# Order of the first stage of a conditioned transformer layer: normalising and turning one super-tile ahead, and the order of the first loads

## What was changed

While a super-tile is projected, VectorE works on the next one in six pieces, one behind each of the groups 0 to 5; TensorE turns the next super-tile between groups 7 and 8 of this one; ScalarE copies the turned banks to `xT` as the last group of this super-tile lets go of each part of it. The store of `xm` of the next super-tile is issued ahead of group 8. The loads of `x` and of the mask are issued apart. At the start the load of `W_ada` is issued first, on ScalarE's queue, followed by `x`; the small vectors that the angles need are four loads instead of ten and have a semaphore of their own; `Wq` is loaded into a buffer of its own; super-tile 0 is normalised ahead of the modulation, and only the modulation of batch 0 stands ahead of its scale and shift.

```diff
# VectorE
+            def normalise(v, piece):
+                if piece == 0:   # bn_stats x4
+                if piece == 1:   # bn_aggr x4, then var_ready
+                if piece == 2:   # wait for std, reciprocal
+                if piece == 3:
+                    if not first_tile(v):
+                        dve.wait_ge(xt_psum, v * DB + 4)
+                        dve.wait_ge(xm_stored, v * 16)
+                    ...          # subtract and multiply x4, then x_used
+                if piece == 4:   # times scale x4
+                if piece == 5:   # plus shift x4, then xm_ready
...
                     for g in range(NG):
                         ...
+                    if g < 6 and not last_tile(u):
+                        normalise(u + 1, g)
# TensorE
                 for g in range(NG):
+                    if g == TURN_AFTER and not last_tile(u):      # TURN_AFTER = 8
+                        turn(u + 1)
                     pe.wait_ge(proj_used, u * NG + g + 1)
                     for c in range(DB):
+                        if g == 0:
+                            pe.wait_ge(xt_ready, u * DB + c + 1)
                         ...
+                        if g == NG - 1 and c < DB - 1:
+                            last.then_inc(xt_free, 1)
# ScalarE
+            def copy_turned(v):
+                for c in range(DB):
+                    act.wait_ge(xt_psum, v * DB + c + 1 + 4)
+                    if not first_tile(v):
+                        if c < DB - 1:
+                            act.wait_ge(xt_free, (v - 1) * (DB - 1) + c + 1)
+                        else:
+                            act.wait_ge(proj_ready, v * NG)
+                    nc.scalar.copy(xT[:, c, :], bankT[c][:]).then_inc(xt_ready, 1)
             def tile(u):
+                penalty(u, 0), penalty(u, 1), spread(u + 1), penalty(u, 2), penalty(u, 3)
+                load_mask(u + 1)
+                act.wait_ge(x_used, u + 2)
+                load_x(u + 2)
+                copy_turned(u + 1)
# SyncE
                 for g in range(NG):
+                    if g == TURN_AFTER and not last_tile(u):
+                        store_xm(u + 1)
# start: order of the loads
-  SyncE: freqs, timestep, 8 x theta/phi, b_ada, bk, bq, bv, W_ada, Wk, Wq, Wv;  ScalarE: x, mask
+  SyncE: freqs, timestep, theta, phi, Wk, b_ada, bk, bq, Wq, Wv, bv;  ScalarE: W_ada, x, later the mask
-            dve.wait_ge(small_in, 14 * 16)
+            dve.wait_ge(angles_in, 4 * 16)
# start: TensorE
-  modulation of both batches, bias turn, wait for all weights, loop
+  modulation(0), bias turn, modulation(1), turn(0), wait for the weights, loop
```

More of the change, by code:

```diff
@@ L104, in phase_a @@
         xT = sb("xT", [P, DB, TOK])
+        wq_loaded = sb("wq_loaded", [P, DB, D])
         mask_in = sb("mask_in", [P, QT, S], U8)
@@ L115, in phase_a @@
         by_dim_ready = sem("by_dim_ready")
-        small_in = sem("small_in")
+        angles_in = sem("angles_in")
+        bias_ld = sem("bias_ld")
+        b_ada_in = sem("b_ada_in")
+        bv_in = sem("bv_in")
         w_ada_in = sem("w_ada_in")
-        w_in = sem("w_in")
+        wk_in, wq_in, wv_in = sem("wk_in"), sem("wq_in"), sem("wv_in")
         a_chain = sem("a_chain")
@@ L133, in phase_a @@
         xt_ready = sem("xt_ready")
+        xt_free = sem("xt_free")
         proj_ready = sem("proj_ready")
@@ L144, in phase_a, with first_tile, last_tile @@
         STORES = 2 * 64 + 16
+        TURN_AFTER = 8
+        LN_LINKS, PART_LINKS = 4, 2 * DB
         def by_dim(columns):
             return columns.rearrange("p (h d) -> p d h", d=DH)
+        def first_tile(u):
+            return isinstance(u, int) and u == 0
+        def last_tile(u):
+            return isinstance(u, int) and u == NU - 1
         block = ctx.enter_context(nc.Block())
@@ L161, in _ @@
         def _(sp):
[L162 to L177, removed]
+            def row(v, n):
+                return v.rearrange("(o n) -> o n", o=1).to_broadcast([P, n])
@@ new lines, in _ @@
+            sp.dma_start(freq[:], freqs.rearrange("(c p) -> p c", p=P), allow_slow_non_contiguous=True).then_inc(angles_in, 16)
+            sp.dma_start(t_int[:], row(timestep, B)).then_inc(angles_in, 16)
+            sp.dma_start(angle[:, 8:10], row(theta, B)).then_inc(angles_in, 16)
+            sp.dma_start(angle[:, 10:12], row(phi, B)).then_inc(angles_in, 16)
+            sp.dma_start(v_out[:], Wk.rearrange("(c p) n -> p c n", p=P)).then_inc(wk_in, 16)
+            sp.dma_start(b_ada_all[:], row(b_ada, 2 * D)).then_inc(b_ada_in, 16)
@@ new lines, in _ @@
+            sp.dma_start(bias_in[:, 0, :], bk.rearrange("(c p) -> p c", p=P), allow_slow_non_contiguous=True).then_inc(bias_ld, 16)
+            sp.dma_start(bias_in[:, 1, :], bq.rearrange("(c p) -> p c", p=P), allow_slow_non_contiguous=True).then_inc(bias_ld, 16)
+            sp.dma_start(wq_loaded[:], Wq.rearrange("(c p) n -> p c n", p=P)).then_inc(wq_in, 16)
+            sp.dma_start(wv[:], Wv.rearrange("(c p) n -> p c n", p=P)).then_inc(wv_in, 16)
+            sp.dma_start(bv_all[:], row(bv, D)).then_inc(bv_in, 16)
@@ L180, in _ @@
                 sp.sem_inc(stored[i], 16)
[L181 to L205, removed]
@@ new lines, in store_xm, with tile @@
+            def store_xm(v):
+                sp.wait_ge(xm_ready, v + 1)
+                sp.dma_start(xm_scratch[bass.ds(v, 1)].rearrange("u p n -> (u p) n"),
+                             xm[:].rearrange("p t n -> p (t n)")).then_inc(xm_stored, 16)
+            def tile(u):
+                b, s = u // NS, u % NS
+                for g in range(NG):
+                    if g == 6:
+                        sp.wait_ge(pen_ready, u * QT + QT)
+                        sp.dma_start(pen_scratch[bass.ds(u, 1)].rearrange("u p n -> (u p) n"),
+                                     pen[:].rearrange("p t n -> p (t n)")).then_inc(pen_stored, 16)
+                    if g == TURN_AFTER and not last_tile(u):
+                        store_xm(u + 1)
+                    if g < 2 * DB:
+                        sp.wait_ge(staged, u * 2 * DB + g + 1)
+                    else:
+                        sp.wait_ge(proj_used, u * NG + g + 5)
+                    i = g % 4
+                    if g < 2 * DB:
+                        to = k_rows if g < DB else q_rows
+                        parts = (part_hi, part_lo, part_lo, part_hi) if g < DB else (part_hi, part_lo, part_hi, part_lo)
+                        for n, part in enumerate(parts):
+                            sp.dma_start(to[bass.ds(b * DB + i, 1), n * P:(n + 1) * P, bass.ds(s * TOK, TOK)].rearrange("o r n -> (o r) n"),
+                                         part[:, i, :].bitcast(F32)).then_inc(stored[i], 16)
+                    else:
+                        sp.dma_start(v_heads[bass.ds(b * H, H), :, bass.ds((s * QT + i) * DH, DH)].rearrange("h p d -> p h d"),
+                                     v_out[:, i, :].rearrange("p (h d) -> p h d", h=H)).then_inc(stored[i], 16)
@@ L206, in _ @@
+            store_xm(0)
+            with sp.Fori(0, NU - 1) as u:
+                tile(u)
+            tile(NU - 1)
             for i in range(4):
                 sp.wait_ge(stored[i], 16 + NU * STORES)
-            sp.wait_ge(xm_stored, 16 + NU * 16)
+            sp.wait_ge(xm_stored, NU * 16)
             sp.wait_ge(pen_stored, 16 + NU * 16)
@@ L212, in _, with load_x, load_mask, permute @@
         def _(act):
-            def load_tile(u):
-                act.dma_start(xin[:].rearrange("p t n -> p t n"),
-                              x[bass.ds(u, 1)].rearrange("u (t p) n -> p (u t) n", p=P)).then_inc(x_in, 16)
+            def load_x(u):
+                act.dma_start(xin[:], x[bass.ds(u, 1)].rearrange("u (t p) n -> p (u t) n", p=P)).then_inc(x_in, 16)
+            def load_mask(u):
                 act.dma_start(mask_in[:], mask[bass.ds(u, 1)].rearrange("u (t p) n -> p (u t) n", p=P)).then_inc(mask_ld, 16)
-            load_tile(0)
+            def permute(w, loaded):
+                nc.scalar.copy(w[:].rearrange("p c (i d h) -> p (c i) d h", d=DH, h=4),
+                               loaded.rearrange("p c (i h d) -> p (c i) d h", d=DH, h=4)).then_inc(by_dim_ready, 1)
+            def spread(v):
+                act.wait_ge(var_ready, v + 1)
+                nc.scalar.activation(std[:], mean_var[:, :, 1], ACT.Sqrt, bias=eps_a[:]).then_inc(std_ready, 1)
+            def copy_turned(v):
[4 more added lines that the diff above has]
+                            act.wait_ge(xt_free, (v - 1) * (DB - 1) + c + 1)
+                        else:
+                            act.wait_ge(proj_ready, v * NG)
+                    nc.scalar.copy(xT[:, c, :], bankT[c][:]).then_inc(xt_ready, 1)
+            def penalty(u, t):
+                if t == 0:
+                    act.wait_ge(mask_ld, u * 16 + 16)
+                    act.wait_ge(pen_stored, u * 16 + 16)
```

(170 more changed lines are left out.)

## What the kernel has to compute

```python
# x: (2, 2048, 512) float32; 16 heads of 32; feed-forward width 2048
def layer(src, src_mask, timestep, attention_bias, ...):
    emb = silu(sin_emb(timestep)) @ W_ada + b_ada            # W_ada: (512, 1024)
    scale, shift = split(emb[:, None, :], 2, axis=-1)
    x = ln(src) * (1.0 + scale) + shift
    q, k, v = heads(x @ Wq + bq), heads(x @ Wk + bk), heads(x @ Wv + bv)
    scores = einsum('bhqd,bhkd->bhqk', q / sqrt(32), k) + attention_bias
    probs = softmax(where(src_mask, -inf, scores))
    ctx = merge_heads(einsum('bhqk,bhkd->bhqd', probs, v))
    x = x + (ctx @ Wo + bo)
    h = ln(x) * g2 + beta2
    return x + (gelu2(h @ W1 + b1) @ W2 + b2)
# then pairs of elements of each row are rotated by angles theta and phi (one of each per batch)
```

## Where the time went without the edit

| what | value |
|---|---|
| time, median of 3 runs | 3677.97 us |
| profiled execution, own time | 3678.13 us |
| profiled execution, span | 3676.1 us |
| mean granted TensorE clock | 0.972 |
| PE busy | 3436.5 us (93%) |
| DVE busy | 2488.7 us (68%) |
| ACT busy | 1893.6 us (52%) |
| POOL busy | 2077.3 us (57%) |
| HBM traffic | 246 GB/s over the span |
| transposes of stage B (L655): count, busy | 8192, 1091.8 us |
| first instruction of stage B on DVE starts at | 508.22 us |

### Profiler output for the unedited kernel

The page is one execution under the profiler, slowest core; times in us unless marked ns, Lnnn a source line. Parts: engine busy times, 40 slices in busy tenths (PEclk is TensorE's granted clock), DMA queues, the critical chain, the costliest instruction groups (busy, mean ns, idle before and its releaser), DMA issues. The chain is left out here.

```text
span 3676.1 us, 61259 instructions
## 1 busy us (share of the span) xinstructions
PE 3436.5 (93%) x18338; PEld 1956.3 (53%) x18338; DVE 2488.7 (68%) x4176; ACT 1893.6 (52%) x2544; POOL 2077.3 (57%) x642
## 2 busy tenths in 40 slices
PE   6787779999999999999999999998499999999997
PEld 2333336666666666666666666665244444444443
DVE  3444449999999999999999999997333424434332
ACT  2212228888888888888888888886111111111110
POOL 0000039999999999899999899996112202201100
PEclk9898889999999999999999999999799999999999
DMA  6787789999999999999999999996612202201100
GB/s 235 231 262 249 242 311 373 349 344 347 352 394 348 352 344 351 374 367 350 343 348 350 394 348 350 349 346 218 181 42 69 69 0 68 68 19 49 46 12 12
DMA packets 291097, 906.13 MB, mean 246 GB/s; under 512 B 94208, under 2 KB 94208, under 8 KB 214272
## 3 DMA queue, kind: packets, MB, share of 16 engines
q1 hardware_dynamic: 238976, 805.14, 61.4%
q10 hardware_dynamic: 49536, 92.29, 7.3%
q0 software_dynamic: 2560, 8.39, 0.6%
HBM read 763.12 MB, written 142.61 MB: 246 GB/s over the span
## 5 line engine op out<-in xcount | busy, mean ns | idle before, releaser
L478 POOL TENSOR_TENSOR ring<-ring,penb 128x1856 f32<-128x1856 f32 x512 | 1904.0, 3756 | 629.3 <-DMA penb<-pen_scratch 543.6
L574 ACT ACTIVATE ring<-ring,low 128x2048 f32<-128x2048 f32 x512 | 1028.7, 2009 | 317.4 <-DVE low L542 317.4
L655 PEld LDWEIGHTS b_T<-ident,ring 128*128 128x128 f32 x8192 | 890.4, 141 | 429.7 <-DVE probT L526 426.6
L655 PE MATMUL b_T<-ident,ring 128*128 128x128 f32 x8192 | 1091.8, 276 | 2.6 <-DVE probT L526 2.6
L542 DVE CUSTOM_DVE_ANT_0 ring<-scores,ring 128x1024 f32<-128x1024 f32 x512 | 627.2, 1225 | 176.8 <-PE scores L621 154.8
L526 DVE COPY probT<-b_T 128x512 f32<-128x512 f32 x1024 | 702.6, 686 | 4.9 <-PE b_T L655 4.8
L542 DVE CUSTOM_DVE_ANT_0 ring<-scores,ring,low_part 128x1024 f32<-128x1024 f32 x512 | 652.8, 1275 | 0.4
L621 PE MATMUL scores<-keys,queries 128*128 (+1 forms) x2048 | 621.7, 425 | 21.0 <-DMA queries<-q_rows 16.6
L678 PE MATMUL bank_ctx<-probT,values 128*32 128x512 f32 x4096 | 544.9, 604 | 0.0
L584 ACT COPY probT<-b_T 128x512 f32<-128x512 f32 x1024 | 538.0, 575 | 3.0 <-PE b_T L655 3.0
L845 POOL TENSOR_TENSOR y_out<-rot_a,rot_b 128x512 f32<-128x512 f32 x32 | 41.6, 1299 | 785.9 <-DVE rot_b L1003 785.9
(11 more groups left out here) (101 smaller groups left out, 1940.2 us busy)
## 6 DMA issues: line engine op xcount, KB each, us to landing
ring<-in_fside_Bx16xSxS SPq DMA_DIRECT2D x512, 1024.0 KB, 7.5
keys<-k_rows SPq DMA_DIRECT2D x64, 1024.0 KB, 8.6
values<-v_heads ACTq DMA_DIRECT2D x128, 256.0 KB, 5.3
queries<-q_rows SPq DMA_DIRECT2D x128, 256.0 KB, 8.0
ctx_scratch<-ctxp ACTq DMA_DIRECT2D x128, 256.0 KB, 6.6
parts<-ctx_scratch SPq DMA_DIRECT2D x128, 256.0 KB, 4.9
k_rows<-part_hi SPq DMA_DIRECT2D x64, 256.0 KB, 2.9
k_rows<-part_lo SPq DMA_DIRECT2D x64, 256.0 KB, 2.9
```

The source lines that it names most:

```text
L478: nc.gpsimd.tensor_tensor(ring[:, j, 0:POOL_MASKED], ring[:, j, 0:POOL_MASKED], penb[:, j, 0:POOL_MASKED], ALU.add).then_inc(masked, 1)
L574: nc.scalar.activation(ring[:, k, :], ring[:, k, :], ACT.Exp, bias=low[:, k:k + 1], scale=-1.0, accum_out=column(sums_all, trip, k)).then_ ...
L655: last = nc.tensor.transpose(turn_bank(slot, n)[:, c * P:(c + 1) * P], ring[:, slot, at:at + P], ident[:])
```

## A guess before measuring

The prediction took transfers as the new limit, at about 46 us per super-tile: some 78 us less over seven super-tiles plus 18 us at the start, in all 96 us, hence 3582 us, between 3560 and 3608 us 8 times in 10.

## Measured

Change in run time: -3.4%.

| | before | after |
|---|---|---|
| time, median | 3677.98 us (4 runs, 3676.59 to 3678.41) | 3552.77 us (4 runs, 3551.07 to 3554.42) |
| span of the profiled execution | 3676.1 us | 3552.1 us |
| mean granted TensorE clock | 0.972 | 0.984 |
| first projection starts | 55.35 us | 35.24 us |
| period, k projection to k projection (mean of 7) | 57.82 us | 43.07 us |

The changed kernel is faster: ratio 0.966, 95% interval 0.9643 to 0.9677.

What follows compares the result with a forecast made beforehand.

Steps and rivals of the forecast that it cites:

- TensorE waits for the normalising in a serial loop, and the change hides it: Stage A: TensorE waits 11.65 us for VectorE's normalising and 0.75 us for the copy; both get hidden under the projection.
- The turn should run at full clock, about 2.1 us: Stage A's turn, 3.67 us before: 16 transposes at stage B's 0.133 us each take about 2.1 us.
- Transfers are the new limit, at about 46 us per super-tile: Stage A: DMA engines, busy 45 us per super-tile, set the period; 11 us less over seven super-tiles, some 78 us.
- TensorE alone would need some 44 us, and the time would be 3566 us: Stage A, alternative case: TensorE stays the limit at 44 us per super-tile, giving about 3566 us; no separate chance.
- The start: Before the first projection: angles about 8 us earlier, normalising off the path 10 to 12 us; 18 us less in all.
- SyncE's queue holding the xm store and making the kernel slower: Stage A: xm store and normalising held behind q stores, period about 3 us longer, some 3682 us; slower: chance 0.02.

## Looking back

### Why the forecast was too high: the transfers were sized by their busy share

The main cause of the outcome: normalising the next super-tile while this one is projected takes away TensorE's wait of 11.7 us in each of seven periods (81.9 us in the trace of before) and, with it, a fall of the clock. With this undone and only the new start and the new waits kept, the kernel took 3649.6 us; with it, 3552.8 us. That is 96.8 of the 125 us: 81.4 us of waiting, by the trace of the kernel without it, and some 15 us of clock. The rest is about 20 us at the start, 6 us in the periods, which the trace puts down to copies waited for one quarter at a time, and some 2 us at the end of the stage, to which the forecast gave no term and where the last k projection of before had taken 15.85 instead of 13.90 us.

- **"TensorE waits for the normalising in a serial loop, and the change hides it": right.** The period from one super-tile to the next fell from 57.82 to 43.07 us. Nothing came back as another wait of TensorE before the last turns; stages B and C changed by 1 us.
- **"The turn should run at full clock, about 2.1 us": right in kind, a little high.** It occupies TensorE 1.75 us (start to next start) after the change. That the long turn of before was the clock is shown: with TensorE kept busy through the unchanged wait, the turn took 1.96 us instead of 3.67 us, and the kernel 14.9 us less. The rows of before read a granted clock of 0.55 around the turn, hence mostly its lower level of 1.2 GHz. The Trainium skill ("TensorE: Matmul & The Clock Gate", Part 1: The HAM clock gate) states that TensorE's clock stands at half rate by default and that activity releases it; by that rule, this trace and that run agree.
- **"Transfers are the new limit, at about 46 us per super-tile": the step that failed.** It took the busy share of the DMA engines, 0.81 of 56 us or 45 us, for time that the transfers need, put 1 us on it, and had TensorE wait for them. The runs show TensorE's own work of 42.95 us as the limit: five of the seven periods are 42.95 us with TensorE never idle, and with 0.98 MB less to load per super-tile all seven are, while the kernel's time stayed (3552.2 us). The busy time was not fixed either: six windows of before, each of about one period, read a share of 0.775 on average, or 44.8 of 57.8 us, at about 255 GB/s, and the same transfers took 43.07 us at a share of 1.00 to 1.01 and 338 GB/s after the change. What made it shorter is not shown. Against 46 us the measured 43.07 us are 2.9 us less in each of seven periods, 20.5 of the 29 us by which the forecast was too high. Another 4.7 us are the old period rounded down to 57 us with the product put at 78 us (7 x 11 is 77), 2 us are the start and 1.6 us the end of the stage.
- **Still, the worry had a core: the transfers came close.** One more store of 1.05 MB per super-tile cost 16.6 us, three cost 49 us; 0.98 MB less of mask gained nothing (3552.2 us). The transfers alone need an estimated 42.8 us, on a straight line through the periods of those two kernels with more stores (45.49 and 50.80 us), and TensorE needs 42.95 us. By this estimate the changed kernel stands where both meet, and the last two periods of 43.2 and 43.5 us are the first that the stores touch.
- **"TensorE alone would need some 44 us, and the time would be 3566 us": the mechanism that held, sized too high.** Three projections of 13.73 us and a turn of 1.75 us are 42.95 us. The forecast's own terms, 41 us and 2.1 us, add up to 43.1 us and not to 44; and 44 us make 3569 us against its period of 57 us, or 3563 us against 57.8 us. With 43.1 us against 57.8 us it would have been 3677.97 - 7 x 14.7 - 18 = 3557 us, close to the measured 3552.8 us and below the stated range.
- **The start: 18 us forecast, 20.1 us measured.** The angles began 5.7 us earlier (11.8 instead of 17.5 us, not 8 us earlier), since the last of the four small loads still lands only at 11.7 us, with large loads queued after it; that these held it up was not tested. The other 14.4 us are TensorE's wait of 12.20 us for the normalising of super-tile 0 ahead of its first turn, which is gone, and 2.5 us less from that turn's start to the first projection (4.21 us before, 1.75 us after, at full clock and without a wait for the copy), against 0.4 us more for the modulation. The forecast had 10 to 12 us for the normalising.
- **SyncE's queue holding the xm store and making the kernel slower: did not happen** with the bytes of this kernel. With three more stores of 1.05 MB per super-tile in that queue six of the seven turns wait about 5 us, and the time is still 3602 us, less than before.

The Trainium skill ("Perfetto Trace Analysis", Identifying the Most-Contended Engine) advises judging DMA by its HBM utilization and not by occupancy, as 16 engines make occupancy misleading. By that rule the trace agrees: in two neighbouring windows of before, 198 to 205 us and 205 to 211 us, the share read 0.99 at 398 GB/s and 0.97 at 243 GB/s, and stage B of the same run (517 to 560 us) moved 417 GB/s at 1.02.

What stays open: whether separate counters for the k, q and v stores, which now share one, would give VectorE and so TensorE more slack; and whether the stretches at low rate after the v stores (237 GB/s at a share of 0.94 from 78 to 92 us) come from their short rows of 128 bytes or from SyncE's issue, which took up to 12 us for three of those stores. No run changed any of these.

### What to carry to other kernels

Before hiding work under a busy engine, write out that engine's own sum from its rows, to the tenth of a microsecond; it is the floor of the new period, and here it was the answer. Size the transfers by their bytes too, and as a range: here about 14.7 MB per super-tile (255 GB/s over 57.8 us) make an estimated 45 us at the 330 GB/s of the projections of before (170 to 211 us) and 42 us at the 353 GB/s of its best stretch of q stores, a range around TensorE's 43 us and not a limit above it. When TensorE waits again and again, count the slower clock behind the wait as part of its price: here it was 15 us beside 82 us of waiting. When two limits meet after a change, a run with a little more and one with a little less of one of them tells which binds.

### What was not expected of the hardware

- A DMA share of 1.00 to 1.02 goes with very different rates: 338 GB/s in the changed kernel's super-tiles, 342 to 364 GB/s with three more stores, and 418 GB/s in stage B. Extra stores of 1.05 MB, whose rows are 8 KB, lengthened the period by 2.65 us each, an estimated 396 GB/s, on top of a share that already read full.
- The Trainium skill ("DMA: Bandwidth & Descriptors", Where 436 GB/s comes from) gives 435 GB/s as the ceiling of the 16 ports. The trace agrees over windows of 14 us and more, of which the highest read here is 419 GB/s (changed kernel, 63 to 78 us).
- Twelve matmuls per super-tile that nobody needs, put into TensorE's wait of the kernel before, made it 14.9 us faster with that wait unchanged: the granted clock read 1.00 instead of 0.88 over a period.
